# Making the last chunk's queries of layer 1 beside the first score maxima, and loading the first pairs of heads from the stage before

### What does this kernel compute?

```python
x = x + _L0_ffn_ref(_layernorm(x), ...)     # out = y weighted by combine; out = _ln(out + xf, ln_g, ln_b)
x = x + _L1_xattn_ref(_layernorm(x), ctx_1024, ...)

def _L1_xattn_ref(x1, x2, wq, wk, wv, wo, bo):     # 16 heads of 16
    q = (x1 @ wq.T).reshape(b, n, HEADS, HEAD_DIM).transpose(0, 2, 1, 3)
    ...
    dots = jnp.einsum('bhnd,bhmd->bhnm', q, k) * SCALE
    attn = jax.nn.softmax(dots, axis=-1)
    out = jnp.einsum('bhnm,bhmd->bhnd', attn, v)
    ...
    return out @ wo.T + bo
```

### Which lines change?

The normalised rows, transposes, products and parts of the last chunk move from `combine0` into `attention1`: the transposes follow maxima 7 and 8 of the list `before` on TensorE, the two units follow 13 and 14, and VectorE subtracts their low parts after its maximum 19. Its root and shift are GpSimd's first work there, and its normalised rows now come from ScalarE as those of the other chunks do. SyncE stores its parts in `attention1` and waits for all stores only before it loads step 8. Once the stores of chunks 0 and 1 have landed, `combine0` issues the loads of steps 0 and 1, ahead of the stores of chunk 2. In `combine0`, VectorE's subtractions of chunk q - 2 stand ahead of the moments of chunk q instead of behind them. The core of the diff (the lines that build the state and the signatures are left out):

```diff
+                pairs = Group()
+                pairs.q2, pairs.k2, pairs.loaded = q2, k2, [sem(f"loaded8_{b}") for b in range(BUFS)]
+                qs = queries1_state(sem, lambda *x: sb(scope, *x), x1, xn, kv1)
+                stage(combine0, c, d, psum, x1, y, wgt, pairs, qs, kv1)
+                stage(attention1, a, d, c, psum, pairs, qs, kv1, vS.rearrange("p (t e) -> p t e", t=KT), av1, xy, r1)
...
+def queries1_state(sem, sb, x, xn, kv1):
+
+    qs = Group()
+    qs.x, qs.xn = x, xn
...
+
+def chunk_tiles(q):
+    return slice(q * CHUNK // P, (q + 1) * CHUNK // P)
+
+
+def lift_rows(pool, nc, qs, q):
+
+    ts = chunk_tiles(q)
+    pool.wait_ge(qs.rstd_ready, q + 1)
+    nc.gpsimd.tensor_tensor(qs.lift[:, ts], qs.mv[:, ts, 0], qs.rstd[:, ts], ALU.mult).then_inc(qs.lifted, 1)
+    pool.wait_ge(qs.lifted, q + 1)
+    nc.gpsimd.tensor_scalar(qs.lift[:, ts], qs.lift[:, ts], -1.0, None, ALU.mult).then_inc(qs.lift_ready, 1)
+
+
+def norm_rows(act, nc, qs, ch):
+    act.wait_ge(qs.lift_ready, ch + 1)
+    for t in range(ch * CHUNK // P, (ch + 1) * CHUNK // P):
+        nc.scalar.activation(qs.xn[:, t, :], qs.x[:, t, :], ACT.Identity, bias=qs.lift[:, t:t + 1], scale=qs.rstd[:, t:t + 1]).then_inc(qs.xn_ready, 1)
+
+
+def turn_rows(pe, T, c, psum, qs, ch, k, bank):
+    n = CHUNK // P
+    pe.wait_ge(qs.xn_ready, n * (ch + 1))
+    if ch:
+        pe.wait_ge(qs.xT_ready, (ch - 1) * KD + k + 1)
+    for i in range(n):
+        mm = T.transpose(psum[:, bank + k, i * P:(i + 1) * P], qs.xn[:, ch * n + i, k * P:(k + 1) * P], c.ident[:])
+    mm.then_inc(qs.xT_done, 1)
+
+
+def copy_turned_rows(act, nc, psum, qs, ch, bank):
+    if ch >= 2:
+        act.wait_ge(qs.split_done, KD * (ch - 1))
+    for k in range(KD):
+        act.wait_ge(qs.xT_done, ch * KD + k + 1)
+        nc.scalar.copy(qs.xT[ch % 2][:, k, :], psum[:, bank + k, :]).then_inc(qs.xT_ready, 1)
+
+
+def project_unit(pe, T, psum, qs, kv1, ch, m, bank):
+    pe.wait_ge(qs.xT_ready, KD * (ch + 1))
+    for k in range(KD):
+        mm = T.matmul(psum[:, bank, :], kv1.wq[:, k, m * P:(m + 1) * P], qs.xT[ch % 2][:, k, :], start=(k == 0), stop=(k == KD - 1))
+    mm.then_inc(qs.split_done, 1)
+
+
+def keep_high(act, nc, psum, qs, ch, banks):
+    for m in range(KD):
+        u = ch * KD + m
+        act.wait_ge(qs.split_done, u + 1)
+        if u >= RING:
+            act.wait_ge(qs.stored[u % RING], u // RING * 3 * DMA)
+        nc.scalar.copy(qs.hi[:, u % RING, :], psum[:, banks[m], :]).then_inc(qs.hi_ready, 1)
+
+
+def keep_low(dve, V, psum, qs, ch, banks):
+    for m in range(KD):
+        u = ch * KD + m
+        dve.wait_ge(qs.hi_ready, u + 1)
+        V.tensor_tensor(qs.lo[:, u % RING, :], psum[:, banks[m], :], qs.hi[:, u % RING, :], ALU.subtract).then_inc(qs.lo_ready, 1)
+
+
+def store_unit(sp, d, qs, u):
+
+    m, ch = u % KD, u // KD
+    heads = slice(m * H // KD, (m + 1) * H // KD)
+    for ready, part, places in ((qs.hi_ready, qs.hi, (0, 2)), (qs.lo_ready, qs.lo, (1,))):
+        sp.wait_ge(ready, u + 1)
+        for i in places:
+            sp.dma_start(d.q1[heads, i * DK1:(i + 1) * DK1, ch * CHUNK:(ch + 1) * CHUNK], part[:, u % RING, :]).then_inc(qs.stored[u % RING], DMA)
+
+
+def load_pair(sp, d, pairs, k):
+
+    cp, g, b = k // (H // G0), k % (H // G0), k % BUFS
+    for h in range(G0):
+        rows = slice(h * P // 2, h * P // 2 + Q1_ROWS)
+        sp.dma_start(pairs.q2[b][rows, 0:S // 2], d.q1[g * G0 + h][:, cp * (S // 2):(cp + 1) * (S // 2)]).then_inc(pairs.loaded[b], DMA)
+        sp.dma_start(pairs.k2[b][rows, :], d.k1[g * G0 + h]).then_inc(pairs.loaded[b], DMA)
...
-            for u, (m, ch) in enumerate(UNITS):
-                heads = slice(m * H // KD, (m + 1) * H // KD)
...
-                sp.wait_ge(stored[b], len(UNITS) // RING * 3 * DMA)
+            for u in range((NC - 1) * KD):
+                store_unit(sp, d, qs, u)
+                if u == LOADED_AFTER:
+                    for b in range(RING):
+                        sp.wait_ge(qs.stored[b], (u + 1) // RING * 3 * DMA)
+                    sp.wait_ge(filled, BUFS)
+                    for k in range(BUFS - 1):
+                        load_pair(sp, d, pairs, k)
...
             for q in range(GROUPS):
                 root(0, q)
-                root(1, q)
                 if q < GROUPS - 1:
-                    pool.wait_ge(rstd_ready[1], q + 1)
-                    nc.gpsimd.tensor_tensor(lift[:, tiles(q)], mv[1][:, tiles(q), 0], rstd[1][:, tiles(q)], ALU.mult).then_inc(lifted, 1)
-                    pool.wait_ge(lifted, q + 1)
-                    nc.gpsimd.tensor_scalar(lift[:, tiles(q)], lift[:, tiles(q)], -1.0, None, ALU.mult).then_inc(lift_ready, 1)
+                    root(1, q)
+                    lift_rows(pool, nc, qs, q)
...
+            for ch in range(NC - 1):
+                norm_rows(act, nc, qs, ch)
+                copy_turned_rows(act, nc, psum, qs, ch, TURN)
+                keep_high(act, nc, psum, qs, ch, [SPLIT + (ch * KD + m) % RING for m in range(KD)])
...
+                keep_low(dve, V, psum, qs, ch, [SPLIT + (ch * KD + m) % RING for m in range(KD)])
...
                 each(q, lambda t: V.scalar_tensor_tensor(got[:, t, 0:D], got[:, t, D:2 * D], wgt[:, 1, t:t + 1], got[:, t, 0:D], ALU.mult, ALU.add))
+                if q >= 2:
+                    lows(q - 2)
                 moments(0, q, got)
                 each(q, lambda t: V.scalar_tensor_tensor(got[:, t, 0:D], got[:, t, 0:D], mv[0][:, t, 0:1], kv1.gain, ALU.subtract, ALU.mult))
                 dve.wait_ge(rstd_ready[0], q + 1)
                 each(q, lambda t: V.scalar_tensor_tensor(x[:, t, :], got[:, t, 0:D], rstd[0][:, t:t + 1], x[:, t, :], ALU.mult, ALU.add))
                 moments(1, q, x)
-                if q >= 2:
-                    lows(q - 2)
-            dve.wait_ge(rstd_ready[1], GROUPS)
-            for t in range((GROUPS - 1) * Q, NT):
-                V.tensor_scalar(xn[:, t, :], x[:, t, :], mv[1][:, t, 0:1], rstd[1][:, t:t + 1], ALU.subtract, ALU.mult).then_inc(xn_last, 1)
             lows(GROUPS - 2)
-            lows(GROUPS - 1)
...
+            for ch in range(NC - 1):
                 for k in range(KD):
...
+                    turn_rows(pe, T, c, psum, qs, ch, k, TURN)
                 for m in range(KD):
...
+                    if ch * KD + m >= RING:
+                        pe.wait_ge(qs.lo_ready, ch * KD + m - RING + 1)
+                    project_unit(pe, T, psum, qs, kv1, ch, m, SPLIT + (ch * KD + m) % RING)
...
+    LAST = NC - 1
+    TURN_BANK, UNIT_BANKS = 0, (2, 7)
+    TURNS_AT, UNITS_AT, LOWS_AT = (7, 8), (13, 14), 19
...
-            for k in range(BUFS - 1):
-                load(k)
             sp.dma_start(r.bo[:], a["bo"].unsqueeze(0).broadcast_to([P, D])).then_inc(r.bo_loaded, DMA)
             sp.dma_start(r.gate[:], a["gate1"].rearrange("(k p) e -> p k e", p=P)).then_inc(r.gate_loaded, DMA)
             sp.dma_start(r.w[:], a["woT"].rearrange("(k p) n -> p k n", p=P)).then_inc(r.wo_loaded, DMA)
+            for u in range(LAST * KD, NC * KD):
+                store_unit(sp, d, qs, u)
             for k in range(STEPS):
...
                 if k + BUFS - 1 < STEPS:
                     if k >= 1:
                         sp.wait_ge(prob_used, NP + k * KT * SUB)
-                    load(k + BUFS - 1)
+                    if k + BUFS - 1 == PAIRS:
+                        for b in range(RING):
+                            sp.wait_ge(qs.stored[b], NC * KD // RING * 3 * DMA)
+                    load_pair(sp, d, pairs, k + BUFS - 1)
...
         @block.scalar
         def _(act):
+            norm_rows(act, nc, qs, LAST)
+            copy_turned_rows(act, nc, psum, qs, LAST, TURN_BANK)
+            keep_high(act, nc, psum, qs, LAST, UNIT_BANKS)
...
-            for one in before:
+            for i, one in enumerate(before):
                 place_read(*one)
+                if i == LOWS_AT:
+                    keep_low(dve, V, psum, qs, LAST, UNIT_BANKS)
...
         @block.gpsimd
         def _(pool):
+            last = chunk_tiles(LAST)
+            pool.wait_ge(qs.var_ready, NC)
+            nc.gpsimd.tensor_tensor(qs.rstd[:, last], qs.var[:, last], c.mhalf[:, last], ALU.pow).then_inc(qs.rstd_ready, 1)
+            lift_rows(pool, nc, qs, LAST)
...
             for t in range(0, NT, 4):
+                if t == NT - 4:
+                    pool.wait_ge(qs.xn_ready, NT)
                 nc.gpsimd.tensor_tensor(x3[:, t:t + 4, :], x3[:, t:t + 4, :], r.bo[:].unsqueeze(1).broadcast_to([P, 4, D]), ALU.add).then_inc(r.bo_added, 1)
...
-            for one in before:
+            for i, one in enumerate(before):
                 fill_place(*one)
+                if i in TURNS_AT:
+                    turn_rows(pe, T, c, psum, qs, LAST, TURNS_AT.index(i), TURN_BANK)
+                if i in UNITS_AT:
+                    project_unit(pe, T, psum, qs, kv1, LAST, UNITS_AT.index(i), UNIT_BANKS[UNITS_AT.index(i)])
```

(63 more changed lines are left out.)

### What did one profiled run look like?

One profiled execution on the slowest core, in us unless ns is written; L12 is line 12 of the kernel. 1 busy time (PEld: TensorE's weight loads), 2 busy tenths in 40 slices (PEclk: granted clock), 3 DMA queues, 4 the chain that ended last, 5 costly groups with the idle time before them and its releaser, 6 DMA issues. The chain is left out here.

```text
span 1665.9 us, 30337 instructions
## 1 busy us (share of the span) xinstructions
PE 1473.1 (88%) x9956; PEld 725.7 (44%) x9957; DVE 1129.5 (68%) x2659; ACT 913.9 (55%) x1909; POOL 453.4 (27%) x404
## 2 busy tenths in 40 slices
PE   7886999999979859999555999999999999739998
PEld 3433444444438626665421233333333324527776
DVE  8715777777734646766669999999999993511111
ACT  4453777777730113332230899999999997212221
POOL 7632666666631543333312000000000000221111
PEclk9987999999989879999875899999999999859999
DMA  6445222226327311112221000100000100523341
GB/s 217 130 140 174 88 87 88 87 88 189 105 70 287 129 64 58 55 55 94 102 84 38 14 14 14 26 14 14 26 14 14 26 2 1 197 86 129 134 143 46
DMA packets 102505, 139.18 MB, mean 84 GB/s; under 512 B 16079, under 2 KB 80214, under 8 KB 101982
## 3 DMA queue, kind: packets, MB, share of 16 engines
q1 hardware_dynamic: 95966, 123.58, 23.5%
q0 software_dynamic: 6400, 13.83, 2.5%
HBM read 81.42 MB, written 60.47 MB: 85 GB/s over the span
## 5 line engine op out<-in xcount | busy, mean ns | idle before, releaser
L2300 ACT ACTIVATE prob<-psum 128x512 f32<-128x512 f32 (+1 forms) x832 | 445.9, 595 | 95.5 <-PE psum L2424 83.6
L2338 DVE TENSOR_REDUCE mx<-psum 128x2 f32<-128x802 f32 x512 | 470.5, 986 | 22.7 <-PE psum L2408 21.6
L2438 PE MATMUL psum<-prob,big 128*32 128x256 f32 (+1 forms) x3328 | 267.2, 393 | 4.6 <-ACT accs L2294 4.6
L908 POOL TENSOR_SCALAR attention_room<-attention_room 128x416 f32<-128x416 f32 x128 | 200.4, 1566 | 171.6 <-DVE attention_room L942 171.6
L2408 PE MATMUL psum<-k,q 48*128 48x401 f16 x1024 | 184.4, 356 | 30.6 <-DVE mx L2338 15.6
L951 DVE CUSTOM_DVE_ANT_0 mask_area<-psum,mask_area 128x416 f32<-128x416 f32 x256 | 140.6, 587 | 51.3 <-PE psum L991 51.3
L918 ACT ACTIVATE attention_room<-mask_area,attention_room 128x416 f32<-128x416 f32 x256 | 162.1, 636 | 21.1 <-DVE attention_room L951 21.1
L2424 PE MATMUL psum<-q,k 49*128 49x512 f16 (+1 forms) x832 | 167.7, 388 | 0.0
L2381 POOL TENSOR_TENSOR rstd<-var,mhalf 128x1 f32<-128x1 f32 x8 | 5.1, 640 | 527.5 <-DVE var L1438 527.5
L976 PE MATMUL psum<-mask_area,attention_room 128*64 128x512 f32 (+1 forms) x512 | 137.4, 616 | 1.2 <-DVE big L936 1.2
L927 ACT COPY mask_area<-psum 128x512 f32<-128x512 f32 (+1 forms) x128 | 95.4, 746 | 68.6 <-PE psum L1008 61.9
(11 more groups left out here) (282 smaller groups left out, 2102.8 us busy)
## 6 DMA issues: line engine op xcount, KB each, us to landing
xbuf_d<-zeros SPq DMA_DIRECT2D x8, 2064.0 KB, 9.9
big<-in_w SPq DMA_DIRECT2D x16, 1024.0 KB, 9.4
w<-in_w SPq DMA_DIRECT2D x2, 4096.0 KB, 23.6
xbuf_d<-zeros SPq DMA_DIRECT2D x1, 6168.0 KB, 29.3
rows<-xbuf_d SPq DMA_DIRECT2D x8, 771.0 KB, 4.9
rows<-xbuf_d SPq DMA_DIRECT2D x40, 129.0 KB, 2.1
k<-k_d SPq DMA_DIRECT2D x32, 150.1 KB, 3.2
qh_d<-high SPq DMA_DIRECT2D x32, 128.0 KB, 1.8
```

Source lines behind the costliest of these rows:

```text
L908: nc.gpsimd.tensor_scalar(prob[u % TLAG][:, 0, :], prob[u % TLAG][:, 0, :], recip[:, u % TLAG, 0:1], None, ALU.mult).then_inc(pool_scaled, 1)
L2300: nc.scalar.activation(prob[0:n_keys, i % NP, :], psum[0:n_keys, SCORE + i % SCORE_PLACES, :], ACT.Exp, scale=DK1 ** -0.5).then_inc(exp_do ...
L2338: V.tensor_reduce(out, psum[:, place(n):place(n) + G0, 0:MAX_BLOCK], AX.X, ALU.max).then_inc(max_free, 1)
L2438: mm = T.matmul(psum[s * VW:(s + 1) * VW, ACC, cols], vS[0:n_keys, t, h * VW:(h + 1) * VW], prob[0:n_keys, (n * SUB + s) % NP, cols], star ...
```

### What were the times without the change?

| | us |
|---|---|
| median of 3 runs | 1665.08 (1663.15 to 1667.09) |
| the profiled execution | 1667.68 |
| its span | 1665.9 |
| PE busy | 1473.1 (88%) |
| DVE busy | 1129.5 (68%) |
| ACT busy | 913.9 (55%) |
| mean granted TensorE clock | 0.935 |

### What was predicted before the run?

Bound by the combination's tail, then VectorE's chain of 512 reductions from the first maximum on. First maximum 12.9 us earlier minus 6.5 us of insertion gives 6.4 us gained: 1658.7 us, range 1655 to 1662.5.

### Faster or slower?

The kernel needs nearly the same time, 0.44% less.

| | before | after |
|---|---|---|
| median, us | 1664.49 (5 runs) | 1657.23 (5 runs, 1656.0 to 1658.11) |
| ratio | | 0.9956, 95% interval 0.9944 to 0.9967 |
| the profiled execution, us | 1667.68 | 1656.98 |
| its span, us | 1665.9 | 1655.2 |

The kernel is 7.26 us faster, 0.44%.

What follows compares the result with a forecast made beforehand.

Steps and rivals of the forecast that it cites:

- The attention opens near 864.3, and the first maximum starts with it.: Joint of combination and attention: opening near 864.3 with the first pair loaded, first maximum 12.9 us earlier than 877.23.
- The early loads hide 5 us.: Start of the attention: its first pair is already loaded at the opening, where before the maximum started at 877.23 after loads.
- The insertion of the last chunk's transposes, products and subtractions between the maxima costs 6.5 us.: Between the first maxima: VectorE stalls about 6.5 us, its subtractions add 1.28 us; 6.5 us taken as likeliest cost together.
- the 4.3 us of a full clock: Between the first maxima: at full clock VectorE's stalls would be near 3 us, with subtractions of 1.28 us besides.
- The whole attention moves with the first maximum.: Attention: VectorE's chain of 512 reductions of 0.986 us bounds it, so a first maximum 12.9 us earlier moves it all.
- the 21.6 us for which VectorE's maxima wait for TensorE: VectorE's chain of 512 reductions: from the first maximum on it was said to wait for TensorE 21.6 us in all.
- The last chunk is gone from the tail.: End of the combination: without the last chunk, stores end near 862.5, where before they were issued until 868.50.
- The other side, an opening only 4 us earlier because loads hold up the stores of chunk 2.: Store queue: loads delay six stores, opening some 4 us earlier, insertion costs its full 8 us: 1669 us; slower 0.04.

### Why was the prediction right?

The main cause of the 7.26 us: the first score maximum starts 13.7 us earlier, and work put between the maxima takes 5.9 us of that back. The difference, 7.8 us in the traces, stands at the end of the first attention step (step 0) and is carried by VectorE's chain of maxima to the end. Of the parts that a run undid alone, issuing the loads in the stage before is worth most (3.5 us to the end of step 0). The forecast was 1658.7 us, 6.4 us faster; measured were 1657.23 us. Times "from zero" count from the first moments of the combination in the same trace; a step is merged when VectorE has joined its partial maxima, and a maximum starts with TensorE's first product for it. A chunk is the queries of 512 tokens, in two units; the low part of a unit is the last piece to be made, by a subtraction on VectorE.

- *The attention opens near 864.3, and the first maximum starts with it.* It opened at 863.98, the first maximum started at 864.16, 13.07 us earlier than the 877.23 of before (13.72 us from zero). The 13.72 us have three parts: the last store of the combination is issued 5.9 us earlier (46.37 instead of 52.30 us from zero), the opening no longer waits until the stores have landed (0.76 us behind that issue instead of 3.67), and the first maximum no longer waits for its loads (0.18 us behind the opening instead of 5.06). Two errors cancelled in the forecast of the opening, by luck: the last store was put near 862.5 and its issue ended at 863.22, and the opening was put 1.8 us behind it and not 0.76. No run undoes the wait for the stores or the order of the subtractions alone. With only these two changed the opening came 2.9 us sooner behind the last store, but that store 1.8 us later, and the first maximum started 1.1 us earlier; the times didn't tell that kernel from the one before.
- *The early loads hide 5 us.* With the loads alone put back into the attention the first maximum waited for them until 866.89 and the kernel kept only 3.3 of its 7.3 us. The loads hide 4.9 us of waiting, but they also put the opening off by 1.6 us, so they bring the first maximum forward by 3.3 us. The loads need the first two chunks' queries in DRAM: SyncE ends those stores at 853.21 and issues the first load only at 855.93, when they have landed. The Trainium skill, "DMA: Bandwidth & Descriptors", section "Two DMAs through the same engine are not ordered", says that a DMA which reads what an earlier one writes must wait for that one's semaphore. The trace agrees: the 2.7 us are that wait. No other store was ready in that time (the next high part came at 858.24).
- *The insertion of the last chunk's transposes, products and subtractions between the maxima costs 6.5 us.* It costs 5.95 us in the trace of the change, and 5.84 us by the kernel that leaves the inserted work out. This is the mis-sized term, in its parts: stalls of 6.5 us and 1.28 us of subtractions were itemised (7.8 us), and 6.5 us were then taken as a choice between that and the 4.3 us of a full clock; VectorE's holes are 4.37 us. TensorE's inserted work took 7.57 us and not 8.2, since the second unit found the clock at 2.4 GHz (3.34 us for the first unit, 1.99 us for the second), and VectorE's second place and TensorE's spare time hid 3.2 us of it and not 1.7.
- *The whole attention moves with the first maximum.* It does: with the insertion left out, step 0 is merged 5.84 us earlier and step 15 6.0 us earlier, both from zero. One reading was wrong without harm: the 21.6 us for which VectorE's maxima wait for TensorE were counted from the first maximum on, but 11.5 us of them are the wait ahead of it. The spans of the two profiled executions differ by more (10.7 us), but what the trace of before loses beyond step 0 can't be put down to the change. From step 0 to step 15 it took 467.2 us against 465.8 after, and behind that 292.0 us against 289.8; the kernel that differed from before only in the missing wait and the order of the subtractions took 466.3 and 289.6 us there.
- *The last chunk is gone from the tail.* That is so, but it is a small part of the gain. With everything but that move the kernel was still 5.0 us faster (3.0 to 7.2), and by the trace 6.2 of 7.8 us remained. The move starts the first maximum 7.7 us earlier and pays 5.9 to 6.1 us of it back in the holes between the maxima: it is worth 1.6 us by the trace, which the times can't resolve. Even that hangs on the granted clock: the chunk's products took 5.40 us where they stayed in the combination, against 3.71 us before, and these 1.7 us are as much as the whole 1.6. So it stays open whether the move gains anything. The forecast had the sum nearly right and left open which part made it; the early loads made the largest part of it (3.5 us with the chunk moved; 5.1 us with the chunk left in place, 89.43 against 84.32 us to the merge of step 0).
- *The other side, an opening only 4 us earlier because loads hold up the stores of chunk 2.* The effect is there, but small. From the first early load at 855.93 to the end of the sixth store behind them at 863.22 SyncE's queue issued without a pause. With the loads put back into the attention these stores ended at 44.81 us from zero instead of 46.37. The last low part of that chunk was ready late too in the trace of the change (861.63 and not near 860, its products having taken 6.42 us), but that did not set the end: with the inserted work left out the products took 5.34 us, the last low part was done at 42.99 us from zero as with the loads put back, and the stores still ended at 46.47. So the loads held the stores up by some 1.6 us, and the attention opened 8.8 us earlier all the same. The 1669 us of this other side also took an opening 4 us earlier for a first maximum 4 us earlier; with the loads already issued, the wait of 5 us behind the opening would have been saved as well, and its sum would have been near 1664 us (an estimate from its own terms).

### What carries over to other kernels?

At the joint of two stages look at three things apart: the wait for stores that nobody reads yet, the loads that the next stage needs first, and the tail's own work. A load that only needs early stores can be issued inside the stage before, but it takes its turn in the queue: the early loads cost the stores behind them 1.6 us where the queue had no pause, and nothing with the last chunk left in the combination, where the stores ended at 54.07 us from zero with the early loads and at 54.08 us without them. Work that is moved from an idle joint into a chain bound by another engine has to be priced by that engine's holes: here 7.57 us of TensorE work became 4.4 us of holes, and with 1.3 us of subtractions these ate three quarters of what the move gave.

### What did the runs show of the hardware?

The granted clock differed between traces for the same eight products: the last chunk's took 3.71 us in the kernel before, where the stretch from 860 to 865 us stood at 1.00, and 5.40 us in both kernels that left them in the combination with the subtractions moved ahead (0.70 on the mean from 865 to 870 us in one of them). TensorE had stood idle for 1.72 us before that chunk's transposes in the first and for 2.82 us in the other two; whether that made the difference, or chance did, is not shown. The 1.7 us are more than some of the parts under study. In step 0 TensorE works 0.52 us and waits 0.38 us for VectorE, over and over, and its clock is 0.50, that is 1.2 GHz; it rises to 2.4 GHz during the inserted products (0.51 from 875 to 880 us, 1.00 from 880 to 885) and falls again among the maxima behind them (0.67 from 885 to 890).

The Trainium skill, "TensorE: Matmul & The Clock Gate", section "What's actually happening", calls the slow clock the default that activity releases. The trace agrees: 0.50 while TensorE has holes between the maxima, 1.00 behind the products that filled them.
